# Making the first dense layer's neighbour sums inside the edge pass before it

### What is the reference?

```python
# third network: a weight per edge, then sums by target
theta = x[dst] - x[src]
w = sigmoid(relu(theta @ W1 + b1) @ W2 + b2)
agg = segment_sum(w * theta, dst)
third = agg + indeg * (x @ W4 + b4)
...
# last network: three layers; the first takes h = relu(layernorm(x + third))
for i in range(3):
    agg = l2norm(segment_sum(x[src], dst) / denom)
    out = agg @ Wl[i].T + bl[i] + l2norm(x) @ Wr[i].T
    x = relu(out) if i != 2 else out
```

### Which lines change?

The 48 blocks of rows that the third network's edge pass finishes are taken in parts of 7, 7, 7, 7, 7, 7, 4 and 2. As soon as a part's rows are there, they are multiplied with their counts for all 14 halves, between the pass's own tiles: a piece is two blocks of one half (four matmuls of 448 columns), and a part's pieces are spread over the first 60 tiles after its rows are ready (the last part's come behind the pass). ScalarE loads and widens the counts, VectorE adds each half's sum of a part to a total in SBUF, and `high` and `low` write each block's split row into SBUF. The 49th block is done in the short loop behind the pass. The first dense layer then takes its sums from `acc`. For the PSUM it needs, the pass's `sums` has one buffer instead of two, and `pa` and `pb` of `Layer2` share a bank. `wide` (the second network's large tiles) is closed before the pass instead of after it.

```diff
+SOON_SIZES = (7,) * 6 + (4, 2)
+SOON_PARTS = [sum(SOON_SIZES[:q]) for q in range(len(SOON_SIZES) + 1)]
...
+SOON_SLOTS = 8
+SOON_SHEETS = 3
+SOON_LAG = 8
+SOON_SPAN = 60
...
+            HALVES = 2 * CHUNKS
...
+                self.units = [(q, g) for q in range(len(SOON_SIZES)) for g in range(self.HALVES)]
+                self.pieces = [(n, lo, min(lo + 2, SOON_SIZES[q])) for n, (q, g) in enumerate(self.units)
+                               for lo in range(0, SOON_SIZES[q], 2)]
...
+            def plan(self):
+                ready = [FIRST_GROUP[SOON_PARTS[q + 1] + 1] * GROUP for q in range(len(SOON_SIZES))]
+                end = TURNS * RING
+                self.pe_at, self.act_at, self.dve_at, self.clear_at = {}, {}, {}, {}
+                made_at = []
+                for q, n in enumerate(SOON_SIZES):
+                    mine = [k for k, (u, _, _) in enumerate(self.pieces) if self.units[u][0] == q]
+                    for m, k in enumerate(mine):
+                        u, lo, _ = self.pieces[k]
+                        at = (min(ready[q] + 1 + m * min(ready[q + 1] - ready[q], SOON_SPAN) // len(mine), end - 1)
+                              if q + 1 < len(SOON_SIZES) else end)
+                        made_at.append(at)
+                        self.pe_at.setdefault(at, []).append(k)
+                        before = max(at - SOON_LAG, made_at[self.freed(k)] + 1 if u >= 2 else 0)
+                        before += before % GROUP == 0
+                        self.act_at.setdefault(min(before, end), []).append(k)
+                    if q >= 2:
+                        self.clear_at[ready[q - 1] + 5] = q
+                for n in range(len(self.units)):
+                    late = made_at[self.last_piece[n]] + 3
+                    late += late % GROUP == 3
+                    late += late % GROUP == 0
+                    if n + 2 < len(self.units):
+                        late = min(late, made_at[self.piece_of[n + 2, 0]])
+                    self.dve_at.setdefault(min(late, end), []).append(n)
...
+            def widen(self, act, k):
+                n, lo, hi = self.pieces[k]
+                if lo == 0:
+                    act.wait_ge(self.sem[f"sheet{n % SOON_SHEETS}"], 16 * (n // SOON_SHEETS + 1))
+                if n >= 2:
+                    act.wait_ge(self.sem["made"], self.freed(k) + 1)
+                some = slice(lo * HALF_COLS, hi * HALF_COLS)
+                nc.scalar.copy(self.worked[:, n % 2, some], self.staged[:, n % SOON_SHEETS, some]
+                               ).then_inc(self.sem["widened"], 1)
+                if k == self.last_piece[n] and n + SOON_SHEETS < len(self.units):
+                    self.load(act, n + SOON_SHEETS)
...
+            def multiply(self, pe, k):
+                n, lo, hi = self.pieces[k]
+                q, g = self.units[n]
+                if g == 0 and lo == 0:
+                    pe.wait_ge(self.dve.sem, self.dve.at("low", SOON_PARTS[q + 1] - 1))
+                if lo == 0 and n >= 2:
+                    pe.wait_ge(self.sem["kept"], n - 1)
+                pe.wait_ge(self.sem["widened"], k + 1)
+                for s in range(lo, hi):
+                    for c in range(2):
+                        last = nc.tensor.matmul(self.ps[:, n % 2, 0:HALF_COLS], self.rows[q % 2][:, s, c, :],
+                                                self.worked[:, n % 2, s * HALF_COLS:(s + 1) * HALF_COLS],
+                                                start=(s == 0 and c == 0), stop=(s == SOON_SIZES[q] - 1 and c == 1),
+                                                skip_group_check=True)
+                last.then_inc(self.sem["made"], 1)
...
+            def keep(self, dve, n):
+                q, g = self.units[n]
+                some = self.total[:, g * HALF_COLS:(g + 1) * HALF_COLS]
+                dve.wait_ge(self.sem["made"], self.last_piece[n] + 1)
+                if q == 0:
+                    nc.vector.tensor_copy(some, self.ps[:, n % 2, 0:HALF_COLS]).then_inc(self.sem["kept"], 1)
+                    return
+                dve.wait_ge(self.sem["kept"], n - self.HALVES + 1)
+                nc.vector.tensor_tensor(some, some, self.ps[:, n % 2, 0:HALF_COLS], ALU.add).then_inc(self.sem["kept"], 1)
...
+            def leave_blocks(self, eng):
+                if eng is nc.vector:
+                    nc.vector.tensor_scalar(acc[:, 0, 0:self.HALVES * HALF_COLS], self.total, counts_hold[:, :], None, ALU.mult)
...
-                sums = tmp.enter_context(psum("sums", [P, 2, 512]))
+                sums = tmp.enter_context(psum("sums", [P, 1 if edge_net else 2, 512]))
...
                                 (per_tile_last if per_tile_last and turn == TURNS - 1 else per_tile)(turn, k)
+                                if edge_net:
+                                    soon.at_tile(eng, first + j)
...
-                            pe.wait_ge(added, n + 1)
-                            nc.tensor.transpose(sums[:, n % 2, 0:WIN], held_sums[:, n % 2, 0:D], ident[0:WIN, 0:WIN])
-                            nc.tensor.matmul(sums[0:1, n % 2, WIN:2 * WIN], held_sums[:, n % 2, D:D + 1], ident[0:WIN, 0:WIN],
+                            pe.wait_ge(added, n + 2)
+                            nc.tensor.transpose(sums[:, 0, 0:WIN], held_sums[:, n % 2, 0:D], ident[0:WIN, 0:WIN])
...
+                if self.in_pass and i in SOON_PARTS:
+                    act.wait_ge(self.sem["rows_clear"], group_of_part(i) + 1)
+                m.done("high", nc.scalar.copy(self.slot_of(act, i, 0), s["h2"][:, :]))
...
+                m.done("low", nc.vector.tensor_tensor(self.slot_of(dve, i, 1), s["h2"][:, :],
+                                                      self.slot_of(dve, i, 0).bitcast(FP), ALU.subtract))
...
-            first = base + (more if l else 0)
+            first = base + (more if l else LAYER_UNITS)
...
+                            if l == 0:
+                                nc.vector.tensor_copy(agg[:, at:at + HALF_COLS], acc0[:, node:node + HALF_COLS]
+                                                      ).then_inc(sem["agg_in"], 1)
+                                return
...
```

More of the change, by code:

```diff
@@ L211, in gnn_kernel @@
         step_block = sb("step_block", [1, STEPS], I32)
+        soon_base = sb("soon_base", [1, len(SOON_SIZES)], I32)
+        soon_slot = sb("soon_slot", [1, STEPS], I32)
+        soon_f = sb("soon_f", [1, STEPS + len(SOON_SIZES)])
         tail_start = sb("tail_start", [1, 1], I32)
@@ L226, in gnn_kernel @@
         acc = sb("acc", [P, 2, NPAD])
+        net = ctx.enter_context(ExitStack())
+        w4, b4, w2, b2 = (net.enter_context(sbuf(n, s)) for n, s in (("w4", [P, D]), ("b4", [P, D]), ("w2", [P, D]),
+                                                                     ("b2", [P, 1])))
         wide = ctx.enter_context(ExitStack())
@@ L438, in first_round, with soon_tables @@
             nc.vector.tensor_copy(iota_col[:, :], iota_col0[:, :])
+        def soon_tables(own):
+            slots, bases = soon_f[:, 0:STEPS], soon_f[:, STEPS:STEPS + len(SOON_SIZES)]
+            own(nc.vector.tensor_copy(slots, step_block[0:1, :]))
+            for q, n in enumerate(SOON_SIZES):
+                some, base = slots[:, SOON_PARTS[q] + 1:SOON_PARTS[q + 1] + 1], bases[:, q:q + 1]
+                own(nc.vector.tensor_reduce(base, some, AX.X, ALU.min))
+                own(nc.vector.tensor_scalar(base, base, float(NODE_BLOCKS - n), None, ALU.min))
+                own(nc.vector.tensor_scalar(some, some, base, float(SOON_SLOTS - 1), ALU.subtract, ALU.min))
+            own(nc.vector.tensor_copy(soon_slot[0:1, :], slots))
+            own(nc.vector.tensor_copy(soon_base[0:1, :], bases))
         def next_round():
@@ L447, in _, with group_of_part, __init__, freed @@
                     nc.vector.tensor_scalar(win[0:1, :], win[0:1, :], WIN, SPARE, ALU.add, ALU.min)
+        def group_of_part(i):
+            return max(q for q in range(len(SOON_SIZES)) if SOON_PARTS[q] <= i)
+        class Soon:
+            NAMES = ["sheet0", "sheet1", "sheet2", "widened", "made", "kept", "rows_clear"]
+            HALVES = 2 * CHUNKS
+            def __init__(self, tmp, bufs):
+                most = max(SOON_SIZES) * HALF_COLS
+                self.total = tmp.enter_context(sbuf("soon_total", [P, self.HALVES * HALF_COLS]))[:, :]
+                self.staged = tmp.enter_context(sbuf("soon_staged", [P, SOON_SHEETS, most], F16))[:, :, :]
+                self.worked = tmp.enter_context(sbuf("soon_worked", [P, 2, most], FR))[:, :, :]
+                self.rows = [tmp.enter_context(sbuf("soon_rows", [P, SOON_SLOTS, 2, D], FR))[:, :, :, :] for _ in range(2)]
+                self.ps = tmp.enter_context(psum("soon_ps", [P, 2, 512]))
+                self.units = [(q, g) for q in range(len(SOON_SIZES)) for g in range(self.HALVES)]
+                self.pieces = [(n, lo, min(lo + 2, SOON_SIZES[q])) for n, (q, g) in enumerate(self.units)
```

(119 more changed lines are left out.)

46 lines of the change are left out of this document (32 added, 14 removed).

### What did one profiled run look like?

One profiled execution on the slowest core, in us unless ns is written; L12 is line 12 of the kernel. 1 busy time (PEld: TensorE's weight loads), 2 busy tenths in 40 slices (PEclk: granted clock), 3 DMA queues, 4 the chain that ended last, 5 costly groups with the idle time before them and its releaser, 6 DMA issues. The chain is left out here.

```text
span 6592.1 us, 134329 instructions
## 1 busy us (share of the span) xinstructions
PE 5968.8 (91%) x44527; PEld 4773.7 (72%) x44527; DVE 4115.6 (62%) x11478; ACT 2587.2 (39%) x6535; POOL 2523.9 (38%) x2576
## 2 busy tenths in 40 slices
PE   3999996999999799999989999978888887999999
PEld 1555554777777688888778888865666665989998
DVE  6777763666666466666546666657777776555544
ACT  3555542333433233333234444432322233554444
POOL 0000000000000577777567777747777774000000
PEclk6999997999999899999999999985555555999999
DMA  5444346555553666666566666645555555777776
GB/s 144 137 127 134 102 134 210 175 191 176 178 171 129 181 186 187 186 186 186 150 191 192 193 192 189 192 124 146 148 148 148 150 148 158 255 239 248 246 262 224
DMA packets 745651, 1163.76 MB, mean 177 GB/s; under 512 B 247969, under 2 KB 571077, under 8 KB 742914
## 3 DMA queue, kind: packets, MB, share of 16 engines
q1 hardware_dynamic: 550786, 590.39, 28.8%
q0 software_dynamic: 147392, 438.33, 24.0%
q10 hardware_dynamic: 46784, 126.44, 5.4%
HBM read 982.50 MB, written 172.42 MB: 175 GB/s over the span
## 5 line engine op out<-in xcount | busy, mean ns | idle before, releaser
L571 POOL DMA_INDIRECT ring<-parts,src_idx x1664 | 1625.2, 977 | 651.0 <-issue 473.1
L571 POOL DMA_INDIRECT ring<-rows_yh,src_idx x832 | 831.3, 999 | 319.7 <-issue 238.6
L2722 PE MATMUL agg_ps<-worked,halved 128*128 128x448 f32 x4060 | 864.1, 370 | 10.0 <-DVE halved L2948 8.3
L2722 PEld LDWEIGHTS agg_ps<-worked,halved 128*128 128x128 f32 x4060 | 758.7, 189 | 72.7 <-issue 8.5
L1218 PEld LDWEIGHTS hid<-agg,big 128*128 128x128 f32 x6272 | 740.6, 192 | 40.7 <-issue 36.2
L1218 PE MATMUL hid<-agg,big 128*128 128x128 f32 x6272 | 757.4, 276 | 0.0
L1109 ACT ACTIVATE strong<-hid,s_b 128x128 f32<-128x128 f32 x1568 | 447.8, 369 | 640.6 <-PE hid L1218 636.5
L2866 ACT CAST worked<-acc 128x1344 fp32r<-128x1344 f16 x294 | 385.9, 1313 | 376.5 <-PE agg_ps L2722 346.6
L2957 DVE CAST worked<-acc 128x1792 fp32r<-128x1792 f16 x294 | 320.9, 1094 | 300.0 <-PE agg_ps L2722 291.1
L693 DVE TENSOR_TENSOR acc<-acc,sums 128x128 f32 x416 | 120.2, 289 | 576.0 <-PE sums L723 455.8
L735 PE MATMUL zt<-ywin,onehot_t 64*128 64x128 bf16 x2496 | 364.1, 304 | 115.1 <-DMA ring<-rows_yh,src_idx 101.1
(11 more groups left out here) (457 smaller groups left out, 10965.8 us busy)
## 6 DMA issues: line engine op xcount, KB each, us to landing
acc<-adj SPq DMA_DIRECT2D x392, 784.0 KB, 5.2
rows_ring<-halves SPq DMA_DIRECT2D x98, 896.0 KB
adj<-big ACTq DMA_DIRECT2D x7, 5488.0 KB
adj<-acc ACTq DMA_DIRECT2D x7, 5488.0 KB
relb<-rel_rows ACTq DMA_DIRECT2D x106, 256.0 KB, 4.3
ring<-parts,src_idx POOLq DMA_INDIRECT x1664
parts<-cut SPq DMA_DIRECT2D x98, 192.0 KB, 1.9
hp<-parts SPq DMA_DIRECT2D x98, 192.0 KB
```

Source lines behind the costliest of these rows:

```text
L571: nc.gpsimd.indirect_dma_start(ring[:, k, 0:YH] if edge_net else ring[:, k, :], None, table, bass.IndirectOffsetOnAxis(ap=src_idx[:, i * R ...
L2722: ins = nc.tensor.matmul(ps[:, 0:HALF_COLS], rows_in[:, c, k * per + s, :], sheet[:, s * HALF_COLS:(s + 1) * HALF_COLS], start=(k == first ...
```

### How fast was the old version?

| | us |
|---|---|
| median of 3 runs | 6595.1 (6592.12 to 6596.13) |
| span of the profiled execution | 6592.1 |
| TensorE busy | 5968.8 (91%) |
| VectorE busy | 4115.6 (62%) |
| ScalarE busy | 2587.2 (39%) |
| GpSimd busy | 2523.9 (38%) |
| third network's edge pass | about 4455 to 5545 |
| first dense layer of the last network | about 5581 to 5927 |

### What did the forecast say?

GpSimd's gathers were taken to bound the edge pass (5.2 us a group) and TensorE the dense layer after it. 120 us added against 180 us saved gave net 60 us faster: 6,535 us, range 6,420 to 6,670 us.

### Faster or slower?

Run time went up by 1.4%.

The changed kernel takes 6681.3 us (6676.9 to 6685.7, 4 runs) beside 6593.6 us (6591.7 to 6596.1) of the kernel before: a ratio of 1.0135, 95% interval 1.0121 to 1.0149. It is slower by 1.3%, where 6,535 us had been predicted. The profiled execution's span is 6679.7 us, 87.6 us over the 6592.1 us of before.

The account below looks back on a forecast made before the run.

Parts of the forecast that it names:

- 120 us added: Third network's edge pass and the stretch behind it: 70 us in groups, plus 10, 15 and 25 us.
- 180 us saved: First dense layer: without 1,372 matmuls (254 us) it falls to 150 us, held by a chain over VectorE and ScalarE.
- the term for TensorE's work in a group: Bursts: at full clock 2.4 us new and 2.2 us old work a group fit under 5.2 us.
- priced at the 185 ns of the dense layer: Bursts: each added matmul costs 185 ns (325.3/1,759), 13 a group, 2.4 us at full clock.
- The old work was halved: Edge pass: TensorE's 4.4 us a group at half clock becomes 2.2 us at full clock.
- For all waits in the bursts 0.4 us a group: Bursts: ScalarE's 5.6 us a group was taken as 6.0 us with waits.
- term of 1.2 us a group for DMA issues: ScalarE in the bursts: about 1.2 us of DMA issues within its 5.6 us a group.
- 15 us for the last part: Behind the edge pass: the last part's work adds 15 us.
- a share of 25 us: Tail blocks, new waits and one buffer of sums fewer add 25 us in all.
- A chain of 10 us for each half chunk: First dense layer: sum in, squares, products, roots, new rows; 14 chains and a 10 us start give 150 us.
- the way to slower: Bursts: TensorE stays at half clock, 9.2 us a group, some 370 us, kernel near 6,810 us; lasting half clock unlikely.
- The reason that was given: Bursts: TensorE is saturated until the clock rises, and saturated it ran at 0.99, so lasting half clock is unlikely.

### Why was the prediction wrong?

The direction was wrong: 60 us faster was predicted, and the kernel became 1.3% slower. Predicted were 120 us added and 180 us saved; measured were 294 us added and 209 us saved.

**The main cause: in the bursts TensorE's own program is longer than the gathers' pace.** A burst is the stretch of 15 groups of four tiles over which one part's pieces are spread. The prediction held that at full clock 2.4 us of new and 2.2 us of old work would fit under the 5.2 us in which GpSimd gathers a group. In a burst of the changed kernel TensorE's matmuls were busy for 6.3 to 6.7 us a group at a mean clock of 0.87 to 0.93, of which the pieces took 3.8 to 4.0 us and the old work 3.0 to 3.2 us (they overlap a little). With its waits a group took 7.1 to 7.6 us instead of 5.2 us. Six bursts of 15 groups are 190 us of the 237 us that the pass lost. Not all of the 190 us is TensorE's work. Taken over 17 groups around each burst, so that every piece lies inside, the loss is 185 us; with ScalarE's widening cut to 64 columns a piece and with the pieces begun five tiles later and their sums fetched two tiles earlier it is still 127 us, and TensorE is then busy for 613.3 of 656.9 us, where the same groups took 529.7 us in the kernel before. The step of the prediction that failed is the term for TensorE's work in a group, 4.6 us at full clock, which was put under the gathers' pace and measured 6.3 to 6.7 us. It was mis-sized in two ways:

- The new matmuls were priced at the 185 ns of the dense layer, where they run in one long row. Cut into pieces of four between the pass's own matmuls they cost 203 ns each and 0.20 us for every turn to the other kind, 1.01 us a piece instead of 0.74 us, and there are 56 turns a part. With the same matmuls in 28 turns a part TensorE's busy time over the same groups fell by 34 us (630.2 to 596.3 us), as 168 turns of 0.20 us should give. The Trainium skill, TensorEngine Tiling (Array Packing), Key Properties, states that a change of tiling mode drains TensorE. The one-hot matmuls in front of and behind a piece have 64 rows and the pieces' have 128, so the 0.20 us agree with it; data types and shapes change with the turn as well, and no run took them apart.
- The old work was halved because the clock doubles. Three one-hot matmuls in front of a piece take 0.42 us at half clock and 0.27 us at full clock, and the old work of a group went from 4.4 us to 3.0 us and more, not to 2.2 us. The Trainium skill, Perfetto Trace Analysis, Identifying the Most-Contended Engine, calls matmul busy time a poor measure of how close TensorE is to its roofline, because matmuls are pipelined. This trace agrees in so far as a busy time of 4.4 us a group at half clock did not show what the same work takes at full clock; no run shows how much of that is the overlap of matmuls.

**Waits in order were too small in the sum.** For all waits in the bursts 0.4 us a group were taken. With ScalarE's widening cut to 64 columns and with the pieces begun later and their sums fetched earlier, both together, the kernel took 6585.9 us, 1.0005 of before instead of 1.0135, and the pass lost 89 us less. Either one alone brought 29 us (the narrow casts) and 54 us (the waits). So over a third of the pass's 237 us went with these two edits. In the bursts 17 of 58 us of it were a shorter busy time of TensorE and the rest idle time. The idle time is a coupling of the engines: TensorE, ScalarE and VectorE each run the pieces inside one program with the sigmoids and turned sums, and TensorE stood 4.1 us at a burst's start for the part's last row. ScalarE's load was read rightly (64 of 106.5 us busy) and was not the limit. Its term of 1.2 us a group for DMA issues came from no row; the trace of the kernel before has 0.7 us a group of them between 5000 and 5400 us (54.9 us).

**Behind the pass** 15 us for the last part and a share of 25 us were taken; the stretch grew by 57.6 us, from 38.7 to 96.3 us. The last part's matmuls end 25 us after the last sum by target, since ScalarE widens, TensorE multiplies and VectorE adds two blocks at a time in turn, and the tail block's copy to fp32r (5.4 us), its 28 matmuls and their sums lie in a row with nothing beside them. And the seventh part, squeezed into the pass's last tiles, cost some 43 us instead of 10 us.

**The saving was right and a little better.** The dense layer without its products fell from 340.6 to 131.3 us. The 209 us are 29 us more than the 180 us predicted: some 14 us because the stretch of before is 340.6 us and not the 327 us of the row that was used, the rest from the chain. (The rest of TensorE's work there was put at some 60 us, and the row gives 387 matmuls of 185 ns, 72 us; nothing was built on it.) A chain of 10 us for each half chunk was estimated, and it is 8.9 us (115.9 us from the first to the last of the 14 halves' sums, for 13 halves). In the changed kernel's timeline one half's sums go in at 5932.24 us and the next ones' at 5941.06 us; in between stand, in order:

```profile
5932.24 0.39 DVE L3217 COPY acc<-acc 128x448 f32<-128x448 f32 x1
...
5932.72 1.62 PE L3074 MATMUL aw_ps<-w,acc 128*128 128x128 f32 x6 [1.45 <-DVE acc L3217]
...
5934.42 0.56 ACT L3130 ACTIVATE sq<-acc 128x448 f32<-128x448 f32 x1
...
5935.03 1.44 PE L3078 MATMUL sq_ps<-ones,sq 128*128 128x1 f32 x6 [0.69 <-ACT sq L3130]
...
5936.91 0.21 ACT L3135 ACTIVATE root<-nrm 128x8 f32<-128x8 f32 x1 [0.15 <-DVE nrm L3240]
...
5937.99 0.87 DVE L3255 SCALAR_TENSOR_TENSOR r<-xw_ps,root,w 128x128 f32<-128x128 f32 x3
...
5938.89 0.87 DVE L3261 SCALAR_TENSOR_TENSOR r<-aw_ps,root,r 128x128 f32<-128x128 f32 x3
...
5941.06 0.39 DVE L3217 COPY acc<-acc 128x448 f32<-128x448 f32 x1
```

**The clock did not stay at half**, as the way to slower had feared (by its own terms that case came to about 6,835 us rather than 6,810 us): it rose to 0.87 to 0.93 in the bursts, and fell back to 0.55 to 0.60 behind them, where it cost little (5.3 us a group). The kernel became slower without it. The reason that was given, that a TensorE which is saturated there gets the full clock, does not hold in every case: with one of four of a piece's matmuls kept, TensorE was busy for 102.1 of 109.1 us of a burst, and the granted clock was 0.50.

### What carries over to other kernels?

Idle time on an engine at half clock is not free room: price the added work at the cost it has between the other work (here 1.01 us a piece and not 0.74 us), price the old work by what it takes at the new clock (here 3.0 us a group and not 2.2 us), and compare their sum with the pace of the engine that leads (5.2 us). Where two kinds of matmul share an engine, fewer and longer pieces save a fixed time each, as far as the engines that feed them do not then hold up the pass (here 11 of 34 us came through). And work that moves to where engines pass results to each other in order brings its own waits: easing them and cutting ScalarE's widening gave back 89 of 237 us.

### What did the runs show that was not expected?

Leaving out matmuls gained almost nothing. With one of four matmuls kept in each piece the kernel took 1.0110 of the kernel before instead of 1.0135 (some 16 us less), and with two of four 1.0133, no difference that is clear of noise. The granted clock in the bursts fell with them: it was 0.87 to 0.93, and became 0.50 to 0.58 with one of four and 0.53 to 0.75 with two. How busy TensorE was did not go with the clock that it got: it was busy for 94% of a burst at 0.50 with one matmul of four, and for 89% of it at 0.92 with all four. A run that takes work from TensorE to learn its price has to be read with the clock beside it: here the pitch of a piece at either clock (0.67 us for one matmul at half, 1.01 us for four at full) told what the kernel's times could not. The Trainium skill, TensorE: Matmul & The Clock Gate, What's actually happening, states that the gate knows only the two levels of 1.2 and 2.4 GHz; the pieces' pitches agree, falling on 0.40 or 0.67 us for one matmul, and the means between are shares of time at either.
